# One is added to the turned normalised rows, and the spectra's biases go into their weights

## The diff under test

The eviction of the turned rows adds one to every element, on ScalarE for the high part and on VectorE for the low part. Then (h + 1) W = h W + (the column sums of W), so the set-up subtracts the sums of the weights from the bias (ab_left), multiplies what is left by the Fourier matrix, and adds 1/256 of it to every row of wf. The three bias products of the spectra go away. Those of V (proj_v) and of the output projection stay.

```diff
-NB = 5
-BK_F, BV_F, BQ_F, B_V, B_O = range(NB)
+NB = 2
+B_V, B_O = range(NB)
...
+                    pool.memset(one[:], 1.0).then_inc(setup_g, 1)
...
+                    chain(v.tensor_reduce(row_sums[:], aw[:], AX.X, ALU.add))
+                    chain(v.tensor_tensor(ab_left[:], ab[:], row_sums[:], ALU.subtract))
                     for i in range(3):
                         for c in range(DC):
-                            chain(v.tensor_scalar(abw[:, i, c, :], tri_sb[:, 1, :], ab[:, i, c:c + 1], None, ALU.mult))
+                            chain(v.tensor_scalar(abw[:, i, c, :], tri_sb[:, 1, :], ab_left[:, i, c:c + 1], None,
+                                                  ALU.mult))
                     for i in range(3):
-                        v.wait_ge(setup_mm, i + 1)
-                        chain(v.tensor_copy(wf_raw[:, i], psum[i][:, :].rearrange("p (c n) -> p c n", c=DC)))
+                        v.wait_ge(setup_mm, 4 + i)
+                        chain(v.tensor_copy(shift[:, i], psum[3 + i][:, 0:D]))
+                    for i in range(3):
+                        chain(v.scalar_tensor_tensor(wf_raw[:, i], shift[:, i].unsqueeze(1).to_broadcast([P, DC, D]),
+                                                     1.0 / D, psum[i][:, :].rearrange("p (c n) -> p c n", c=DC),
+                                                     ALU.mult, ALU.add))
...
-                    for i in range(3):
-                        v.wait_ge(setup_mm, 4 + i)
-                        chain(v.tensor_copy(full[:, BK_F + i], psum[3 + i][:, 0:D]))
...
                     i = ("spec_k", "spec_v", "spec_q").index(name)
-                    add_bias(bank, BK_F + i)
                     pe.wait_ge(hT_lo, st.after(0))
-                    rows_times(bank, hT, w.wf[:, :, i], name)
+                    rows_times(bank, hT, w.wf[:, :, i], name, start=True)
...
-                        act.activation(flat(hT[:, 0]), bank, ACT.Copy).then_inc(hT_hi, 1)
+                        act.activation(flat(hT[:, 0]), bank, ACT.Identity, bias=w.one).then_inc(hT_hi, 1)
...
-                        rest_of(hT, work["turn_h"]).then_inc(hT_lo, 1)
+                        v.scalar_tensor_tensor(hT[:, LO], work["turn_h"][:].rearrange("p (c n) -> p c n", c=DC), 1.0,
+                                               hT[:, HI], ALU.add, ALU.subtract).then_inc(hT_lo, 1)
```

More of the change, by code:

```diff
@@ L140, in decoder_kernel @@
         vec = sb("vec", [P, 4, D])
+        one = sb("one", [P, 1])
         cols = sb("cols", [P, 6, DC])
@@ L171, in decoder_kernel @@
             wf_raw = tb("wf_raw", [P, 3, DC, D])
+            row_sums = tb("row_sums", [P, 3, DC])
+            ab_left = tb("ab_left", [P, 3, DC])
+            shift = tb("shift", [P, 3, D])
             wq_raw = tb("wq_raw", [P, DC, D])
@@ L213, in _ @@
                     pool.memset(unit_eps[:], EPS_UNIT).then_inc(setup_g, 1)
-                    pool.wait_ge(setup_g, 4)
+                    pool.memset(one[:], 1.0).then_inc(setup_g, 1)
+                    pool.wait_ge(setup_g, 5)
                     pool.memset(bias_rows[96:P], 0.0).then_inc(setup_g, 1)
-                    pool.wait_ge(setup_g, 5)
+                    pool.wait_ge(setup_g, 6)
                 @block.tensor
@@ L227, in _ @@
                         last.then_inc(setup_mm, 1)
-                    pe.wait_ge(setup_v, 6)
+                    pe.wait_ge(setup_v, 8)
                     for i in range(3):
@@ L283, in decoder_kernel @@
         w.ident = id_sb
+        w.one = one[:]
         w.ident_bf = idb_sb
@@ L300, in decoder_kernel @@
         feed_forward(nc, w, psum, x1_dram, o_dram, wr_t, wk_t, wv_t, out)
-SETUP_V = 6 + 3 + 2 + 1 + 6 + 3 + 6
+SETUP_V = 2 + 6 + 3 + 3 + 2 + 1 + 6 + 6
 PIECES = [(0, "spec_k"), (5, "turn_o0"), (0, "spec_v"), (1, "turn_g"), (0, "spec_q"), (0, None), (1, "inverse"),
```

## What the kernel has to compute

```python
def unit_projection(x):
    f = jnp.fft.fft(x)
    f = f / (jnp.abs(f) + EPS)
    return jnp.fft.ifft(f).real
...
query = unit_projection(jnp.einsum('bsd,ed->bse', x, Wq) + bq)
keys = unit_projection(jnp.einsum('bsd,ed->bse', x, Wk) + bk)
values = unit_projection(jnp.einsum('bsd,ed->bse', x, Wv) + bv)
x_k = bind(keys, values)
s = jnp.cumsum(x_k, axis=1)
out = unbind(s, query)
...
x = x + _L0_attn_ref(_layernorm(x, axis=-1), ...)
```

## The kernel as it stood

| what | us |
|---|---|
| median of 3 runs | 1283.12 (1276.36 to 1283.72) |
| the profiled execution, its own time | 1279.37 |
| its span, first to last instruction | 1277.3 |
| busy in the span: TensorE, VectorE, ScalarE, GpSimd | 1177.4, 1067.0, 832.3, 619.6 |
| from 200 to 800 us, busy: TensorE, VectorE, ScalarE, GpSimd | 580.8, 565.6, 451.8, 316.4 |
| reduction neg_max<-n_pair on VectorE, 1,024 columns, one | 1.216 |
| set-up stage: VectorE's chain of instructions | from 8.27 to 31.27 |

### Its profile

How to read it: one execution, slowest core, us unless ns; L and a number is a source line. 1 busy time by engine, 2 the same in 40 slices (tenths; PEclk the granted TensorE clock), 3 DMA queues, 4 the chain that set the end, 5 groups by cost and what they waited for, 6 DMA issues and landing times. The chain is left out here.

```text
span 1277.3 us, 28788 instructions
## 1 busy us (share of the span) xinstructions
PE 1177.4 (92%) x9466; PEld 932.5 (73%) x9466; DVE 1067.0 (84%) x2333; ACT 832.3 (65%) x1314; POOL 619.6 (49%) x1005
## 2 busy tenths in 40 slices
PE   7877899999999999999999999999766899999997
PEld 6466677777777777777777777776433788888886
DVE  5268999999999999999999999998511798899885
ACT  0245577777777777777777777776642566677664
POOL 0644455455554555545555455553201465556662
PEclk9999999999999999999999999999967899999999
DMA  3127557665576655765557655566402123332221
GB/s 106 34 63 169 128 134 153 147 144 136 131 152 147 142 135 134 152 145 143 134 136 152 144 143 138 137 144 144 106 20 89 50 86 99 99 96 85 90 91 42
DMA packets 135740, 150.72 MB, mean 118 GB/s; under 512 B 10112, under 2 KB 115072, under 8 KB 135680
## 3 DMA queue, kind: packets, MB, share of 16 engines
q1 hardware_dynamic: 135680, 149.96, 48.6%
HBM read 89.63 MB, written 60.29 MB: 117 GB/s over the span
## 5 line engine op out<-in xcount | busy, mean ns | idle before, releaser
L899 DVE TENSOR_REDUCE neg_max<-n_pair 128x4 f32<-128x1024 f32 x256 | 311.3, 1216 | 46.1 <-PE n_pair L659 43.6
L736 ACT ACTIVATE probs<-t_pair 128x1024 f32<-128x1024 f32 x256 | 262.3, 1025 | 57.1 <-PE t_pair L677 54.5
L561 PE MATMUL bank<-wf,hT 128*128 128x256 f32 x1152 | 169.2, 295 | 0.0
L561 PEld LDWEIGHTS bank<-wf,hT 128*128 128x128 f32 x1152 | 150.5, 189 | 2.5
L659 PE MATMUL n_pair<-k_stack,q_stack 48*128 48x256 f32 x1024 | 129.7, 332 | 22.3 <-DVE neg_max L899 22.1
L699 PE MATMUL bank<-probs,v_sb 128*32 128x256 f32 x2048 | 142.2, 397 | 0.0
L659 PEld LDWEIGHTS n_pair<-k_stack,q_stack 48*128 48x128 f32 x1024 | 77.2, 186 | 72.4 <-issue 37.2
L1093 POOL TENSOR_TENSOR o_sb<-q_rows,heads 128x256 f32<-128x256 f32 x64 | 47.2, 738 | 159.9 <-DVE heads L913 159.9
L677 PE MATMUL t_pair<-q_stack,k_stack 51*128 51x256 f32 x1024 | 107.5, 288 | 13.1 <-ACT probs L736 6.8
L807 ACT ACTIVATE spec<-bank 128x512 f32<-128x512 f32 x96 | 57.6, 600 | 86.7 <-PE bank L561 86.7
L1047 POOL TENSOR_TENSOR sq<-spec 128x512 f32<-128x512 f32 x96 | 102.6, 1069 | 22.7 <-ACT spec L807 20.9
(11 more groups left out here) (161 smaller groups left out, 2911.7 us busy)
## 6 DMA issues: line engine op xcount, KB each, us to landing
k_scratch<-k_parts SPq DMA_DIRECT2D x32, 512.0 KB, 2.8
q_scratch<-q_parts SPq DMA_DIRECT2D x32, 512.0 KB, 3.3
k_stack<-k_scratch SPq DMA_DIRECT2D x64, 256.0 KB, 5.2
q_stack<-q_scratch SPq DMA_DIRECT2D x64, 256.0 KB, 6.6
x_sb<-in_x SPq DMA_DIRECT2D x32, 256.0 KB, 2.8
cT<-in_ctx SPq DMA_DIRECT2D x32, 256.0 KB, 2.9
k_stack<-k_scratch SPq DMA_DIRECT2D x64, 128.0 KB, 4.1
q_stack<-q_scratch SPq DMA_DIRECT2D x64, 128.0 KB, 7.2
```

The source lines that it names most:

```text
L561: last = pe.matmul(bank[:, s * D:(s + 1) * D], left[:, part, c, s * P:(s + 1) * P], right[:, other, c], start=(start and s + c + part + ot ...
L736: act.activation(probs[:, 2 * (j % 4):2 * (j % 4) + 2].rearrange("p h s n -> p (h s n)"), t_pair[:], ACT.Exp, scale=SOFTMAX_SCALE).then_in ...
L899: v.tensor_reduce(neg_max[:, st.slot(off), :, 2 * j:2 * j + 2].rearrange("p s c -> p c s"), n_pair[:].rearrange("p (c s n) -> p c s n", c= ...
```

## Forecast, written ahead of the run

The prediction took TensorE to bound the middle of the kernel. It counted a gain of 0.30 us a batch over 30 full batches, 9 us, with the other terms as nothing, and forecast 1274 us, likeliest within 1264 to 1283 us.

## Measured

The kernel now needs 0.6% more time.

The changed kernel takes 1287.29 us, the median of 20 runs, against 1281.01 us of the kernel before. The ratio is 1.006, with a 95% interval of 1.0042 to 1.0079: it is slower by about 6 us. The profiled execution took 1287.67 us.

What follows compares the result with a forecast made beforehand.

Steps and rivals of the forecast that it cites:

- The price of one product: Spectra on TensorE: a bias product costs 0.12 us in place to 0.22 back to back; three a batch 0.36 to 0.66 us.
- The cap on the gain: VectorE's wait for the squares of the last spectrum: faster spectra can close this 0.30 us a batch and no more.
- VectorE's work keeps its length: VectorE's gapless stretch before its wait for the squares: its length stays the same, so no time was counted for it.
- The rival: VectorE: new three-operand instruction or shifted order lengthens its stretches by 0.2 us a batch, giving 1289 us; no separate chance.
- The added one: Eviction on ScalarE and VectorE: costs nothing visible, as each keeps one instruction of the same width.
- The set-up: Set-up: gains a row sum of about 1.8 us and later weights, loses three fifths of bias splitting; zero, within 2 us.

## Looking back

### Why the prediction was wrong

It forecast 1274 us, 9 us faster than the 1283.12 us then known; 1287.29 us came out, outside the range of 1264 to 1283.

**The main cause.** The change made an instruction that it does not touch collide with one on another engine in every batch. Three products of TensorE fewer let the chain from a projection of TensorE (proj_k) over ScalarE's inverse magnitudes (inv) to GpSimd's product with them (bound) run 0.3 us earlier. GpSimd's next instruction, unit_q, which scales the query's spectrum, came 0.40 us earlier against VectorE's normalisation h_sb, a pair of instructions that stayed where it was. The one that begins first holds the other up: an instruction of the pair that takes 0.40 us by itself takes about 1.3 us then and ends 0.15 us after unit_q. Before, h_sb came 0.41 us ahead in most batches and the pair took 0.72 us; in the changed kernel unit_q gets in at the first of the two in 22 of 23 batches, and the pair takes 1.6 to 1.7 us. VectorE's maxima of the scores stand behind it and come 0.9 us later, and TensorE waits for them. It happened in 7 of 23 batches before, and in 23 of 23 after. Taken out alone, the products made the kernel slower by 0.54% (1285.48 us against 1279.63); put back into the changed kernel, as products whose result is overwritten, they brought it to 1280.55 us, a ratio of 1.0014; with unit_q made to wait for h_sb the changed kernel takes 1263.68 us.

**The price of one product was right.** The step took the cost of a bias product on TensorE from its rows: 0.12 us in place to 0.22 back to back, 0.36 to 0.66 us for the three of a batch. A spectrum takes 1.52 us from start to start instead of 1.64. With unit_q made to wait for h_sb in both kernels, so that this collision is gone from both, the three products are worth 0.41 us a batch, 11.3 us in the medians (1274.99 to 1263.68).

**The cap on the gain had the wrong place.** The step said that only the 0.30 us in which VectorE waits for the squares can be won. That wait stayed: 0.30 us a batch in the changed kernel, and 0.30 us (6.7 us in 22 waits) in the changed kernel with the additional wait of GpSimd. The gain came from the other half of the batch, where TensorE stood 0.52 us before bound, GpSimd's product with the inverse magnitudes: between 200 and 800 us these waits add up to 9.9 us in the kernel before with the additional wait, and to 0.6 us in the changed kernel with it. 0.30 us was near the 0.41 measured, by luck. The step had its rows from one batch, where the wait for bound was TensorE's only long one. Over 200 to 800 us TensorE waited 10.1 us for bound in the kernel before and nearly as long, 9.0 us, for VectorE's maxima, the wait that grew to 22.0; and a batch takes 26.58 us on average, not 26.35.

**The step that failed decided the sign: VectorE's work keeps its length.** The prediction says that faster spectra can close VectorE's gap of 0.30 us and no more, "because the stretch of VectorE before it keeps its length". This was said of the stretch up to mag (the magnitudes of the spectra), and there it holds: from the maxima at its start to mag it takes 11.21 us before and after. The sum took it for all of VectorE's work, although the stretch behind mag contains h_sb, whose length depends on what GpSimd does at that moment: the pair went from 0.72 to 1.61 us, where the sum counted nothing. The kernel before showed it: the mean of h_sb was 533 ns and that of h, the same operation on the same shape, 402 ns. Such a difference says that some of the instructions collide already, and the timeline that was read, 500 to 529 us, happened to show a short pair.

**The rival had the right shape.** The strongest way to the other side was that the new three-operand instruction "or a shifted order makes its stretches longer by 0.2 us a batch", which gave 1289 us. The shifted order is what came, with 0.26 us a batch net and 1287.29 us; the three-operand instruction kept its length (682 ns against 681). The rival named neither the instruction nor the engine that would do it, and the stated range, up to 1283 us, left it out. That ScalarE and VectorE keep the same instructions says nothing on when they run.

**The smaller terms.** The added one was said to cost nothing. ScalarE's eviction of hT got longer, from 592 to 687 ns, but the kernel with the products put back, which has this too, has a ratio of 1.0014, with 1 inside its interval. The set-up was taken as zero, give or take 2 us; VectorE's chain of it lasted from 7.60 to 30.49 us, against 8.27 to 31.27 before.

### What to carry to other kernels

Where VectorE and GpSimd both work from SBUF, every shift of one against the other, even one by 0.3 us that comes from a third engine's gain, can turn a short instruction into a long one. Compare the mean of an instruction with its shortest case and with a twin of the same shape elsewhere: a mean well above them (533 ns against 395 and 402 here) is a sign of collisions that a change can multiply or take away. The median does not tell once half the cases are long: in the changed kernel it was 1268 ns, above the mean of 878. Where GpSimd has time to spare, let it wait for VectorE's short instruction to end; here a wait of 0.81 us on GpSimd brought 0.86 us a batch.

The same sign stands at other places of both kernels, and in nearly every batch. VectorE and then GpSimd, kernel before:

```profile
507.37 0.42 DVE L926 TENSOR_TENSOR g_sb<-g_direct 128x254 f32<-128x254 f32 x1
507.70 1.50 DVE L927 TENSOR_TENSOR g_sb<-g_cross 128x254 f32<-128x254 f32 x1
509.13 1.00 DVE L928 COPY g_sb<-g_direct 128x4 f32<-128x4 f32 x1
```

```profile
507.59 1.34 POOL L1039 TENSOR_TENSOR q_parts<-qT,q_parts 128x512 fp32r<-128x512 f32 x1 [3.29 <-ACT q_parts L744]
509.02 1.08 POOL L1047 TENSOR_TENSOR sq<-spec 128x512 f32<-128x512 f32 x1
```

The second of two instructions of one shape takes 1.50 us where the first takes 0.42, and the copy of 4 elements a row takes 1.00 us where its shortest case takes 0.16. Each begins just behind an instruction of GpSimd. No experiment tried these places; together they are about 1.9 us a batch of VectorE, more than the 0.9 us of h_sb.

### What the runs showed of the hardware

The loss is uneven. When h_sb is ahead by 0.41 us, GpSimd loses 0.17 us (1.34 against 1.17); when unit_q comes first or nearly so, VectorE loses 0.9 us (1.61 against 0.72). With the spectra's bias products taken out of the kernel before, there are batches in which unit_q starts 0.06 to 0.09 us behind the pair, and both lose: 1.34 to 1.38 us for unit_q and 1.6 us for the pair. In all 61 long pairs of the four kernels without the added wait, between 200 and 800 us, the instruction that is held ends 0.15 to 0.16 us after unit_q, whichever of the two it is. A lead alone doesn't save a pair of instructions. In the kernel before, in a batch in which the pair leads by only 0.18 us, GpSimd gets in between:

```profile
473.07 1.58 DVE L874 TENSOR_SCALAR h_sb<-x_sb,moments,rstd 128x256 f32<-128x256 f32 x2
```

```profile
473.09 0.20 POOL L1031 TENSOR_TENSOR bound<-kv,inv 128x4 f32<-128x4 f32 x1
473.25 1.25 POOL L1030 TENSOR_TENSOR unit_q<-spec,inv 128x508 f32<-128x508 f32 x1
```

The second instruction of a short pair starts about 0.32 us after the first (0.72 us for two of 0.40). In the same stretch every lead up to 0.21 us was too short, in all four kernels, and with 0.41 or 0.42 us every pair was short. This fits a second instruction that has to be under way before unit_q asks; the bound is worked out from the rows and wasn't tried by itself. The margin is small. The second instruction starts only 0.09 us ahead of unit_q in the short pairs, and with this distance it can also come out the other way. Second instruction and unit_q, first in the kernel before, then in the kernel before without its bias products:

```profile
792.12 0.40 DVE L874 TENSOR_SCALAR h_sb<-x_sb,moments,rstd 128x256 f32<-128x256 f32 x1
792.21 1.34 POOL L1030 TENSOR_TENSOR unit_q<-spec,inv 128x508 f32<-128x508 f32 x1
```

```profile
791.00 1.42 DVE L873 TENSOR_SCALAR h_sb<-x_sb,moments,rstd 128x256 f32<-128x256 f32 x1
791.09 1.17 POOL L1029 TENSOR_TENSOR unit_q<-spec,inv 128x508 f32<-128x508 f32 x1
```

In the one GpSimd pays 0.17 us, in the other VectorE pays 1.0 us; what decides between them stays open. Nor was it found why the kernel before collides in just one batch of three.
